# A recurrence kernel whose block loop gets a prefetch hint on its back edge and a head aligned to a fetch block

**Trace summary.** The page is one execution under the profiler, slowest core; times in us unless marked ns, Lnnn a source line. Parts: engine busy times, 40 slices in busy tenths (PEclk is TensorE's granted clock), DMA queues, the critical chain, the costliest instruction groups (busy, mean ns, idle before and its releaser), DMA issues. The chain is left out here.

```text
span 3830.2 us, 157814 instructions
## 1 busy us (share of the span) xinstructions
PE 3137.1 (82%) x60976; PEld 2577.1 (67%) x60976; DVE 2532.2 (66%) x10856; ACT 1935.1 (51%) x7732; POOL 1059.9 (28%) x1833
## 2 busy tenths in 40 slices
PE   0988888888888888888888888869999999777685
PEld 0877777777777777777777777846666666555432
DVE  6767676767676767667776767756666666666314
ACT  0655555555555555555555555535555555444300
POOL 1233333333333333333333333332222222111100
PEclk9989898989889998999998989979999999888766
DMA  5000000000000000000000000011111110122378
GB/s 197 4 4 4 4 4 4 4 4 4 4 4 4 4 4 4 4 4 4 4 4 4 4 4 4 4 32 56 44 55 44 49 50 33 73 82 82 124 268 275
DMA packets 73150, 149.60 MB, mean 39 GB/s; under 512 B 25505, under 2 KB 31073, under 8 KB 72417
## 3 DMA queue, kind: packets, MB, share of 16 engines
q1 hardware_dynamic: 59920, 120.43, 8.8%
q10 hardware_dynamic: 10320, 11.09, 1.1%
q0 software_dynamic: 2304, 8.39, 0.5%
HBM read 96.22 MB, written 26.48 MB: 32 GB/s over the span
## 5 line engine op out<-in xcount | busy, mean ns | idle before, releaser
L460 ACT ACTIVATE h_parts<-prea 128x64 f16<-128x64 f32 x1024 | 262.4, 256 | 1003.7 <-DVE prea L527 978.3
L385 PE MATMUL ps_ha<-h_parts,w_hi 128*128 128x32 f16 x8192 | 526.9, 179 | 175.8 <-issue 169.7
L385 PE MATMUL ps_hb<-h_parts,w_hi 128*128 128x32 f16 x8192 | 529.0, 178 | 155.7 <-issue 155.7
L385 PEld LDWEIGHTS ps_ha<-h_parts,w_hi 128*128 128x128 f16 x8192 | 423.4, 98 | 281.3 <-issue 198.1
L527 DVE SCALAR_TENSOR_TENSOR prea<-ps_ha,w_scale,xg_all 128x64 f32<-128x64 f32 x1024 | 283.3, 277 | 460.9 <-PE ps_ha L385 431.7
L385 PE MATMUL ps_ha<-h_parts,w_lo 128*128 128x32 f16 x8192 | 518.5, 178 | 0.0
L385 PE MATMUL ps_hb<-h_parts,w_lo 128*128 128x32 f16 x8192 | 518.4, 178 | 0.0
L385 PE MATMUL ps_hb<-h_parts,w_hi_s 128*128 128x32 f16 x8192 | 518.1, 177 | 0.0
L385 PE MATMUL ps_ha<-h_parts,w_hi_s 128*128 128x32 f16 x8192 | 479.5, 178 | 39.4 <-DVE h_parts L538 33.4
L385 PEld LDWEIGHTS ps_hb<-h_parts,w_hi 128*128 128x128 f16 x8192 | 357.3, 97 | 161.8 <-issue 161.8
L568 POOL TENSOR_TENSOR y<-yb,x_sb 128x256 f32<-128x256 f32 x128 | 111.1, 868 | 1043.5 <-ACT yb L453 1043.5
(11 more groups left out here) (226 smaller groups left out, 8182.1 us busy)
## 6 DMA issues: line engine op xcount, KB each, us to landing
w<-in_w SPq DMA_DIRECT2D x32, 1024.0 KB
x_sb<-in_x SPq DMA_DIRECT2D x8, 2048.0 KB, 22.7
r_b<-s_ln SPq DMA_DIRECT2D x32, 512.0 KB, 3.5
mr_b<-s_ln SPq DMA_DIRECT2D x32, 512.0 KB, 4.7
xs<-x_sb SPq DMA_DIRECT2D x32, 512.0 KB, 2.9
out_y<-x_sb SPq DMA_DIRECT2D x32, 512.0 KB, 6.1
s_wn<-wn POOLq DMA_DIRECT2D x16, 512.0 KB, 3.0
wn_c<-s_wn ACTq DMA_DIRECT2D x16, 512.0 KB, 4.6
```

Source lines behind the costliest of these rows:

```text
L385: ins = nc.tensor.matmul(ps_h[half][i][:, (m % 2) * B:(m % 2 + 1) * B], w[:, k, m * 128:(m + 1) * 128], hx[q][:, k, r, :], start=(first an ...
L460: nc.scalar.activation(h_hi[p][:, 2 * half:2 * half + 2, s, :], pre[half][s % 2][:], ACT.Tanh).then_inc(hi_ready[half], 1)
```

**Starting point.**

| what | before |
|---|---|
| median of the timed runs | 3837.21 us |
| span of the profiled execution | 3830.2 us |
| TensorE matmul busy | 3137.1 us (82%), 60976 matmuls, as many weight loads |
| VectorE, ScalarE, GpSimd busy | 2532.2, 1935.1, 1059.9 us |
| instruction fetches (queue q8) | 578 packets, 9.47 MB |
| stretch 1006 to 1018 us (a back edge of the loop) | TensorE busy 6.57 us in 150 matmuls, granted clock 0.72 |
| stretch 1018 to 1030 us (after it) | TensorE busy 11.75 us in 324 matmuls, granted clock 1.00 |

**Computes.**

```python
# x: (32, 128, 32, 32); a sequence of 1024 tokens per image, 128 channels
x = group_norm(x)                                   # then a batch norm
inp = tanhshrink(seq @ w_in.T + b_in)               # 128 -> 256
xgate = inp @ w_ih.T + b_ih + b_hh                  # 256 -> 512
def step(h, xg):                                    # 1024 steps, one after the other
    h_new = tanh(xg + h @ w_hh.T)                   # w_hh: 512 x 512, h: 32 x 512
    return h_new, h_new
_, hs = scan(step, 0, xgate)
x = x + (hs @ w_out.T + b_out)                      # 512 -> 128
t = tokens(x)
t = t + attention(layernorm(t))                     # mask from a spiking scan over the tokens
t = t + experts(layernorm(t))                       # 64 experts, top 8 tokens of each
```

**Change tried.**

`run` opens its loop through a new helper.

```diff
+@contextmanager
+def hinted_loop(eng, count):
+    with eng.bass.Fori(0, count, 1, engines=[eng.engine], hint_back_edge=True,
+                       head_slot={eng.engine: 0}) as it:
+        yield it
...
                 for g in range(FRONT):
                     one(eng, g, g % 2)
-                with eng.Fori(0, (NBLK - FRONT - TAIL) // 2) as it:
+                with hinted_loop(eng, (NBLK - FRONT - TAIL) // 2) as it:
                     for q in range(2):
                         one(eng, it * 2 + (FRONT + q), q)
                 for g in range(NBLK - TAIL, NBLK):
                     one(eng, g, g % 2)
```

More of the change, by code:

```diff
@@ L16 @@
-from contextlib import ExitStack
+from contextlib import ExitStack, contextmanager
 import concourse.bass as bass
```

**Forecast.** TensorE was taken to set the loop's pace. From 38.36 us an iteration, 6.7 us of back edge less 1 us for the branch gave 32.6 us; 60 times 5.8 us, about 345 us, off 3837 us: 3490 us, range 3445 to 3600 us.

**After the run.** Faster: a run takes 9.9% less time than it did.

The changed kernel takes 3463.12 us (3460.04 to 3466.0), the kernel before 3841.26 us in the same comparison. The ratio is 0.9014, with a 95% interval from 0.9 to 0.9027: 378 us less.

The account below looks back on a forecast made before the run.

Parts of the forecast that it names:

- the slow clock that follows: TensorE around the back edge: clock falls to 0.72 and matmuls just behind run slower, so 6.7 us an iteration exceeds the gaps.
- the two gaps: TensorE's stops at each back edge, 3.05 us before the body's first matmul and 2.38 us after ten, 5.5 us an iteration.
- the head fetched early, while the last block still runs: At TensorE's back edge, the hint fetches the loop's head early in each iteration, removing the first stop of 3.05 us.
- with alignment alone the first gap stays, about 3655 us: At the back edge: the hint does nothing, the stop before the first matmul stays, gain 180 us, about 3655 us.
- 1 us for the branch: At each back edge, 1 us left as the cost of the branch itself, so 5.8 us less an iteration.
- 3440 us for a branch that costs nothing: At the back edge: the branch costs nothing once its target is there, kernel at 3440 us.
- The rival of a slower kernel: Back edge: hinted fetch displaces the sequential one, is thrown away; both gaps stay plus 2.9 us, about 4010 us; slower: 0.02.

**Why the prediction was right about the time and wrong about the cause.**

**The cause, as the runs show it.** TensorE's sequencer keeps eight fetch blocks of 256 instructions. The loop body has 1745. In the kernel before, its head stood so late in a block (near slot 232) that the body touched eight blocks, and every iteration fetched nine (434 fetches in 1850 us at 38.36 us an iteration; 531 more than the changed kernel in the whole execution, nine for each of the 59 branches back), with two gaps behind each branch back. Eight are the body's own. The ninth is read here as the block behind the end of the loop, fetched ahead: it pushes one out which the next iteration needs, and from there every block of the body has to come again. The timing of the packets agrees: one starts 2.7 us before TensorE stops at the edge, and the next just after it has stopped. Beginning at slot 0 the body touches seven blocks, the one fetched ahead is the eighth, and the loop runs with no fetch at all: 47 instruction packets in the whole execution instead of 578. Moving TensorE's head alone, without any hint, made the kernel take 3457 us at slot 32 (seven blocks, no fetch in the loop) and 3781 us at slot 160 (eight, 9.0 an iteration). With the other engines' heads at slot 0 as well, slot 64 took 3599 us without the hint.

**Where the time was.** The prediction said that TensorE sets the pace, that it stands still twice in each iteration behind the branch back, and that all of it, with the slow clock that follows, is on the path. That was right. The iteration fell from 38.36 to 32.04 us; times 60 that is 379 us, and the medians differ by 378 us. Of the 6.3 us, 5.5 us are the two gaps. The rest fits the clock, which was 0.72 in the 12 us around an edge before and is 1.00 now: the 150 matmuls there took 43.8 ns each, against 36.3 ns in the next 12 us, an estimate of 1.1 us.

**The failed step: the head fetched early, while the last block still runs.** No run does this. With the hint alone, at the old place, the kernel took 3462 us and fetched nothing between 200 and 2050 us; with the hint and TensorE's head at slot 64 it took 3458 us and fetched nothing either, against 3599 us and 234 fetches without it. So here the hint works by leaving the useless ninth fetch out, after which eight blocks stay.

The loop's exit bears that out. If the block behind the last one of the body has not been fetched, TensorE must stop where that last block ends, unless enough of it is left to cover the fetch. In the changed kernel about 46 slots are left behind the body, and TensorE stops for 2.25 us after 23 matmuls with their 23 weight loads. With the hint alone about 70 are left, and it stops for 1.62 us after 33. With the hint and the head at slot 64 some 240 are left, and it does not stop. With alignment alone, about 46 slots and no hint, it does not stop either.

The Trainium skill, "Runtime: NRT & Kernel Launch", section on instruction fetch mechanics, gives TensorE 128 KiB, 2048 instructions, refilled in blocks of 256; the runs agree, since eight touched blocks stay with the hint. The same section of the Trainium skill says that the store is only two lines, with 32 KiB given beside it, and that a taken branch outside the current two pages must fetch before it goes on. The runs contradict both on TensorE: a branch back over seven blocks costs 0.4 us and no fetch.

**The failed alternative: with alignment alone the first gap stays, about 3655 us.** Alignment alone took 3454 us, ratio 0.901 (0.8994 to 0.9026), the same as the full change with 0.9014 (0.9 to 0.9027). The hint alone has 0.9035 (0.9018 to 0.9051). Each part suffices by itself, and together they give nothing more that the intervals tell apart. The forecast took both gaps for two separate costs with a cure for each, where they were two signs of one overflow. The trace before had the clue: nine fetches in every iteration, though a small store, in which the head misses and the blocks behind it are fetched in order, would explain them just as well. Counting the blocks that the body touches, against what stays, was the step left out.

**The term that was mis-sized: 1 us for the branch.** It was taken from the block that leaves the loop (16.77 us). A back edge whose target is still held costs 0.4 us: 16.23 us against 15.82 us for its neighbour. Sixty times 0.6 us is 36 us, which more than covers the distance from the forecast 3490 to the measured 3463 us. About 9 us go the other way outside the loop (the trace spans differ by 367 us, the loop by 376 us), 4.7 us of it in the blocks behind the exit, where TensorE stops for 2.25 us and VectorE for 1.98 us. The forecast's 3440 us for a branch that costs nothing is a slip in its sum: 60 times 6.7 us off 3837 us is about 3435 us.

**The rival of a slower kernel.** It let the hinted fetch displace the sequential one and add a fetch to each iteration, about 4010 us. The hint does displace the sequential fetch, but inside the loop that is the gain, and its price is a gap of about 2 us on one or two engines at the exit.

**What stays open.** With TensorE's head at slot 64 and no hint only 29 of the 59 edges stall (5.1 us, or 0.4 us), with nine fetches each. There the body ends 17 slots into the eighth block, and at slot 160, where it ends 113 slots in, every edge stalls. A race between the fetch of the ninth block and the branch back would give both, and it forecast the run at slot 160 (3760 to 3800 us, measured 3781 us). The trace of slot 64 fits it too: at a slow edge looked at, one packet starts 0.1 to 0.4 us before TensorE stops and a second just after, and at a fast edge looked at there is neither. What decides the race was not found, and that the early packet holds the block behind the loop was not seen, since the profile shows no addresses. Nor was a body of more than eight blocks tried, where the hint could show whether it also fetches early.

**What to carry to other kernels.**

When an engine stops once per iteration for "issue", count the packets of the instruction queue per iteration and the fetch blocks that the body touches from where its head stands. If all of them are fetched again each time although they nearly fit, move the head or shorten the body until the body and the block fetched ahead both fit, or set the hint so that nothing behind the loop is fetched. Here the moved head or the hint was enough by itself; a shorter body was not tried. A stall of this kind costs more than its gap, since the matmuls behind it run at a lower clock.

**What the runs showed of the hardware that was not expected.**

- TensorE's sequencer holds eight blocks of 256 instructions and runs a loop of 1745 out of them with no fetch from 200 to 2050 us; one block too many does not cost one fetch but nine, an iteration of 38.36 us instead of 32.04 us.
- A shift of TensorE's loop head by 64 slots, with the same instructions in the body and no hint, is worth 146 us (3454 us at slot 0, 3599 us at slot 64). At slot 32, with the other engines' heads unplaced, it is still 3457 us.
- A branch prefetch hint on a loop that fits acts by what it keeps from being fetched: at slot 64 it took q8 from 234 packets to none and the kernel from 3599 to 3458 us.
